# Last layer of a graph network: the fetch's one-hot on VectorE from a 16-bit table, and the eight products by head as one instruction

## What was changed

The row of destinations is loaded as 16-bit numbers relative to the window (`dst_rel`, a table that earlier layers already use, ordered by tile) in place of 32-bit node numbers. The one-hot `at` is one VectorE compare of that row with the partition's number; before, ScalarE made it in two passes (`act_match_at`: a square, then relu(1 - square) with a reordering). The compare for group g + 2 stands on VectorE behind the products of group g. The eight products by head, one instruction each, are one instruction over tile, head and channel.

```diff
-    row = [k.sb(f"w3_row{b}", [P, GROUP], I32, ctx) for b in range(2)]
+    row = [k.sb(f"w3_row{b}", [P, GROUP], F16, ctx) for b in range(2)]
...
-    off, act_step = k.sb("w3_off", [P, TILES, P], F32, ctx), k.sem("w3_act")
...
-            sp.dma_start(row[b][:], row_d[g].partition_broadcast(P)).then_inc(loaded[b], 16)
+            sp.dma_start(row[b][:], t.dst_rel[bass.ds(g, 1), :].rearrange("g n -> (g n)").partition_broadcast(P)).then_inc(
+                loaded[b], 16)
...
+        def match_at(b, turn):
+
+            dve.wait_ge(loaded[b], turn * (16 * LOADS))
+            dve.tensor_scalar(at[b][:].rearrange("p u e -> p (u e)"), row[b][:], t.lane[:, 0:1], None,
+                              ALU.is_equal).then_inc(at_done, 1)
+
+        match_at(0, 1)
+        match_at(1, 1)
         match_of(0, 0)
...
-                for h in range(HEADS):
-                    ins_ = dve.tensor_tensor(m[:, :, h * D:(h + 1) * D], x[:, :, 0:D],
-                                             over(m[:, :, HEADS * D + h:HEADS * D + h + 1], [P, TILES, D]), ALU.mult)
-                ins_.then_inc(msg_done, 1)
+                dve.tensor_tensor(m[:, :, 0:HEADS * D].rearrange("p u (h d) -> p u h d", d=D),
+                                  over(x[:, :, 0:D].unsqueeze(2), [P, TILES, HEADS, D]),
+                                  over(m[:, :, HEADS * D:W].unsqueeze(3), [P, TILES, HEADS, D]),
+                                  ALU.mult).then_inc(msg_done, 1)
+                match_at(b, i + 2)
                 dve.wait_ge(mm_done, g + 1)
                 match_of(g + 1, 1 - b)
...
-        match_at(0, 0, 1)
-        act.wait_ge(at_done, 1)
-        match_at(1, 1, 1)
         weights(0, 0)
         with act.Fori(0, NITER - 1) as i:
             for b in range(2):
-                act.wait_ge(at_done, i * 2 + (b + 2))
-                match_at(i * 2 + (b + 2), b, i + 2)
                 weights(i * 2 + (b + 1), 1 - b)
                 sums(i * 2 + b, b)
-        act.wait_ge(at_done, NG)
-        match_at(NG, 0, NITER + 1)
         weights(NG - 1, 1)
```

More of the change, by code:

```diff
@@ L2634, in l3_edges_windows @@
     block = Path()
-    row_d = ins["dst_idx"].rearrange("(g n) -> g n", n=GROUP)
     @block.sync
```

## The program it belongs to

```python
xp = (x @ W_gat).reshape(n, H, C)
alpha = jax.nn.leaky_relu(a_src[src] + a_dst[dst], NEG_SLOPE)
m = jax.ops.segment_max(alpha, dst, num_segments=n)
ea = jnp.exp(alpha - m[dst])
denom = jax.ops.segment_sum(ea, dst, num_segments=n)
attn = ea / (denom[dst] + 1e-16)
msg = xp[src] * attn[..., None]
out = jax.ops.segment_sum(msg, dst, num_segments=n)
```

## Where the time went without the edit

| | us |
|---|---|
| median of 3 runs | 4211.62 (4203.57 to 4215.48) |
| the profiled execution | 4207.02 |
| its span | 4205.4 |
| the last layer's edge loop in it | 3604 to 3998 |
| busy in that loop: PE / PEld / DVE / ACT / POOL | 283.40 / 225.81 / 232.78 / 315.56 / 42.52 |
| granted TensorE clock in the loop | 0.83 |
| the three short score steps (L2690, L2691, L2692), mean | 0.211, 0.225, 0.220 |
| exponential (L2709) and copy of the sums (L2714), mean | 0.545, 0.427 |

### One profiled run, no edit

How to read it: one execution, slowest core, us unless ns; L and a number is a source line. 1 busy time by engine, 2 the same in 40 slices (tenths; PEclk the granted TensorE clock), 3 DMA queues, 4 the chain that set the end, 5 groups by cost and what they waited for, 6 DMA issues and landing times. The chain is left out here.

```text
span 4205.4 us, 92185 instructions
## 1 busy us (share of the span) xinstructions
PE 2917.0 (69%) x31194; PEld 2068.0 (49%) x31194; DVE 3204.3 (76%) x7054; ACT 1214.5 (29%) x1767; POOL 2094.5 (50%) x1599
## 2 busy tenths in 40 slices
PE   3688788877088878787878277773588886577734
PEld 3677677767044544444444277772122221455532
DVE  2799999999388888888888376762699997455533
ACT  1122222222011111121111011111455554687811
POOL 0488888888133443344334188882666665011100
PEclk9988988998588888888888598885899998788855
DMA  3544444444411111111111654442422223433310
GB/s 39 102 60 60 60 60 60 62 62 57 67 18 20 18 21 20 20 18 20 20 21 18 63 74 69 69 66 25 69 66 61 66 65 52 114 86 89 89 37 5
DMA packets 415710, 217.50 MB, mean 52 GB/s; under 512 B 328872, under 2 KB 364552, under 8 KB 415636
## 3 DMA queue, kind: packets, MB, share of 16 engines
q1 hardware_dynamic: 281060, 167.00, 16.5%
q0 software_dynamic: 134608, 50.03, 15.0%
HBM read 174.64 MB, written 42.21 MB: 52 GB/s over the span
## 5 line engine op out<-in xcount | busy, mean ns | idle before, releaser
L706 POOL DMA_INDIRECT l_src<-w_rows_s,w_to x416 | 767.6, 1845 | 160.6 <-issue 106.0
L1561 PE MATMUL w_pg<-w_wa,w_featT 128*128 128x384 f32 x1672 | 744.6, 585 | 1.6 <-ACT w_featT L1511 0.7
L838 PE MATMUL w_p_g<-h2p,w_oh 128*128 128x96 bf16 x10600 | 552.7, 219 | 171.7 <-DVE w_oh L720 171.7
L838 PEld LDWEIGHTS w_p_g<-h2p,w_oh 128*128 128x128 bf16 x10600 | 528.1, 106 | 207.5 <-DVE w_oh L720 206.2
L720 DVE TENSOR_SCALAR w_oh<-w_row_s,node_id 128x1024 bf16<-128x1024 f16 x1325 | 549.0, 481 | 9.2 <-DMA w_emb<-in_embU 9.2
L2304 POOL DMA_INDIRECT m_xg<-t_x,m_idx x432 | 407.9, 944 | 273.4 <-DMA m_row<-in_dst_idx 144.5
L2354 DVE TENSOR_REDUCE m_red<-m_ps 128x1 f32<-128x1024 f32 x416 | 494.3, 1219 | 14.2 <-issue 8.9
L1445 DVE TENSOR_TENSOR w_prod<-w_pg,hid 128x768 f32<-128x768 f32 x416 | 395.8, 951 | 108.9 <-PE w_pg L1561 100.9
L1351 POOL DMA_INDIRECT w_xg<-t_x,w_idx x424 | 407.7, 962 | 136.2 <-issue 133.8
L1850 POOL DMA_INDIRECT l_src<-w_rows,w_to x208 | 400.3, 1925 | 105.8 <-issue 55.8
L1561 PEld LDWEIGHTS w_pg<-w_wa,w_featT 128*128 128x128 f32 x1672 | 347.8, 227 | 187.7 <-issue 65.8
(11 more groups left out here) (300 smaller groups left out, 4071.4 us busy)
## 6 DMA issues: line engine op xcount, KB each, us to landing
m_row<-in_dst_idx SPq DMA_DIRECT2D x55, 512.0 KB
w_row_s<-src_row SPq DMA_DIRECT2D x108, 256.0 KB
w_row_d<-dst_rel SPq DMA_DIRECT2D x108, 256.0 KB
w_row<-in_dst_idx SPq DMA_DIRECT2D x54, 512.0 KB
w_row<-dst_rel SPq DMA_DIRECT2D x54, 256.0 KB
w_feat<-in_edge_feat SPq DMA_DIRECT2D x54, 128.0 KB
m_xg<-t_x,m_idx POOLq DMA_INDIRECT x432, 2.4
l_dst<-w_rows POOLq DMA_DIRECT2D x52, 132.0 KB, 3.2
```

The costliest lines, as they stand in the source:

```text
L706: pool.indirect_dma_start(out=t.l0_src[n][:], out_offset=bass.IndirectOffsetOnAxis(ap=to[b][:, u:u + 1], axis=0), in_=rows_s[b][:, u, :], ...
L838: mm = pe.matmul(p_g[b][:, u, :], oh[c][:, j, u * P:(u + 1) * P], t.h2p[:, c * BC + j].rearrange("p a d -> p (a d)"), start=False, stop=False)
L1561: mm = pe.matmul(p_g[u % 2][:, h, 0:HALF], featT[nth % 2][:, u * P:(u + 1) * P], wa[:, 3 * h:3 * h + 3].rearrange("k m w c -> k (m w c)"), ...
```

## A guess before measuring

ScalarE was taken to bound the loop before, VectorE's cycle interlocked with TensorE after: 52 x (7.58 - 5.75) = 95 us saved, plus 5 at the start, so 4211.6 - 95 - 5 = 4112 us, range 4085 to 4148.

## Measured

The edit saved 3.2% of the run time.

| us | before | after |
|---|---|---|
| median of 3 runs | 4211.62 | 4074.75 (4073.09 to 4081.1) |
| the profiled execution, its span | 4207.02, 4205.4 | 4081.1, 4079.5 |
| blank store issued, where the stage starts | 3585.61 | 3599.57 |
| first products start | 3604.66 | 3614.00 |
| last group's products start | 3994.98 | 3870.08 |

Faster: the ratio is 0.968, 95% interval 0.966 to 0.971, or 137 us between the medians. Read from its own start, the stage took 424.4 us before and 284.9 after, 139.4 less: 134.2 in the 51 steps from the first to the last products (7.65 us per group before, 5.02 after), 4.6 ahead of them and 0.6 behind. In the profiled execution after, the untouched layers ahead took 14.0 us longer, so those two executions lie only 126 us apart.

The account below looks back on a forecast made before the run.

Parts of the forecast that it names:

- ScalarE's 6.9 us of work in order: Last layer's edge loop before: square 1.15, one-hot 4.76, exponential 0.55, copy 0.43 us set the 7.58 us per group.
- The new limit: Edge loop after: VectorE's one-hot, short steps, exponential, products and compare set the pace, 5.55 us per group, taken as 5.75.
- the interlock with TensorE: Edge loop after: VectorE's and TensorE's cycles interlock through products and buffers, so 5.75 us per group instead of 5.55.
- the bare cycle: VectorE's group after: one-hot 1.22, short steps 0.72, exponential with handovers 0.85, products 2.28, compare 0.48, together 5.55 us.
- The exponential with its two handovers about 0.85: Term of VectorE's cycle per group after: ScalarE's exponential plus the handovers to and from it, about 0.85 us.
- all 11 us of the start saved: Ahead of the loop: ScalarE's two one-hots, about 11 us; the range's low end saves all, the forecast half.
- the slow sums in every group: Range's high end: TensorE's sums at 5.42 us in each group, with the 0.75 us fetch 6.17 us.
- the rival with 4290 us: TensorE stays at its lower clock: sums 7.6, fetch 1.5, 9.1 us per group, about 4290 us; chance of slower 0.03.
- The products as one instruction: VectorE in the edge loop: eight products per head become one of 2,048 elements, 2.28 us against 2.77.
- The start of the stage: Ahead of the loop: half of the 11 us of ScalarE's two one-hots saved, 5 us, as blank stores run there too.

## Review

### Why the kernel got faster, and why the prediction fell short

**The main cause.** Of the 137 us nearly all is the end of one ScalarE pass: the one-hot of the fetch, whose 4.76 us per group came from writing 1,024 results in another order than it read them. With the one-hot left on ScalarE, but made from the tile-ordered 16-bit table, that pass took 1.06 us and the kernel 0.968 of its time before, the same as the whole change (0.968). With the merged products alone it took 0.997, with the compare on VectorE and the table alone 0.972. The engine was not the point; the order of the table was. Part of this gain came by way of TensorE's clock, as told below. The halved row load relieved no wait of the kernel before, where ScalarE waited for no load once the loop ran. Whether the new pace could be held without it is not shown, since every run with the new order also had the 16-bit rows: rows of 32 bits at 4.90 us per group would need about 137 GB/s by estimate (0.67 MB per group), and the kernel before never moved more than 134 in a 5 us stretch of its loop.

The Trainium skill has a rule of this kind for memory in "Advanced Engine Details and Errata", section "SBUF Cachelines": accesses that each fall into another 16-byte line pay a penalty. The 4.76 against 1.06 us agree with it in kind, with results 256 bytes apart against results side by side; the page gives no figure for it, and no run here shows that the lines are the reason.

**What bounds the loop before: right in the engine, wrong in the chain.** The prediction took ScalarE's 6.9 us of work in order as the pace of 7.58 us per group. The trace shows a chain over two groups, 14.8 or 15.9 us in turn: products 2.77, sums 5.4 or 6.5, copy, square, one-hot, exponential. One of the two one-hots was hidden behind products and sums. The merged products alone bore this out: they take 0.48 us less, and that kernel was 14 us faster (8 to 19 by its interval), as when they count once in two groups (26 x 0.48 = 12) and not in every one (25).

**The new limit: right.** It named VectorE's cycle of one-hot, scores, exponential, products and compare. Putting the eight products back into the changed kernel lengthened the steady group from 4.90 to 5.38 us, the 0.48 of the products to the hundredth, while TensorE's gap grew from 0.51 to 0.99.

**The size of that cycle: the step that failed.** The prediction wrote 5.55 us and raised it to 5.75 for the interlock with TensorE; the loop took 5.02 on the mean, 4.90 in the steady part. The missing 0.73 us, times 52, are 38 us, as much as the distance from 4112 to 4074.75. Of it, 0.65 us lie in the bare cycle (the first two points), the rest in the allowance for the interlock:

- "The exponential with its two handovers about 0.85" took 0.43 us. The 545 ns read from the profile held time of the one-hot pass ahead of it on ScalarE: the exponential's bar began 0.5 us before that pass ended, and closed 0.05 us after it. Behind an idle engine it shows 256 ns. With the merged products alone, the long pass still there, it showed 546; in the three other kernels tried, with a short pass or none, 253 to 256. The term was 0.42 us per group too long: 0.29 by the exponential (545 against 256 ns) and 0.13 by the two handovers (0.30 taken, 0.17 measured).
- The durations were added as if each instruction waited for the end of the one ahead. On VectorE the next starts about 0.08 us before it: 2.21, 0.40 and 1.13 us from start to start where the bars show 2.29, 0.48 and 1.22. Together 0.24 us.
- The 0.2 us added for the interlock were 0.12 on the mean, so this allowance was 0.08 too long. In all the 0.12 are 6 us, and some 5 of them lie in the first six steps, where the first sums took 6.77 us and VectorE waited 1.74 us for them and, some groups on, 1.76 us for a row load.

The range does not follow from its own description either. VectorE's bare cycle (5.55 us) with all 11 us of the start saved gives about 4095 us, not 4085, and the slow sums in every group (6.17 us) with nothing saved at the start about 4138, not 4148; no term stands for the ten us at either end.

**TensorE's clock: the bound that moved.** The range's high end took the slow sums, 5.42 us, in every group, and the rival with 4290 us took TensorE at its lower level throughout. The change shortened TensorE's idle time (2.13 us ahead of the fetch and 2.24 behind it, once in two groups) to 0.56 us on the mean ahead of each group's sums. The granted clock rose from between 0.79 and 0.87 to 1.00, and every sum in the steady part took 3.80 us. Here the shorter gaps went with a clock that came back, and the prediction priced only the opposite. It is also part of how the pass's end paid: the slow sums, about 6.0 us on the mean of the two lengths, stood on the chain once in two groups, 2.2 us above 3.80, so that 26 x 2.2 = 57 of the 137 us came through the clock by this estimate. No run changes the clock alone.

**The products as one instruction: right.** The estimate from 256 and 1,024 elements was 2.28 us; it took 2.29. The Trainium skill, "VectorE: DVE Perf Modes", section "The TRN2 errata — SBUF-src ops pay a fixed extra latency per instruction", has (N + 151) / 0.96 ns for a 32-bit addition of two tensors, 2291 for 2,048 elements; the trace agrees with 2291. **The start of the stage: right,** 5 us forecast and 4.6 measured; the prediction halved the 11 us because the blank stores run there too, and beside those stores VectorE indeed stood 6.98 us ahead of its second compare until the second row load had landed.

**What stays open.** With the compare left out of the loop the group took 4.70 us, not 4.50. Waits of VectorE, mostly for late row loads, make up most of the difference (0.14 us per group). GpSimd's adding DMAs, one behind the other at 0.85 + 3.87 us, have nearly the same period, but no copy of ScalarE waited for them; whether they slow the row loads is open. Whether rows of 32 bits in the new order would do is open too.

### What to carry to other kernels

Before an operation is moved to another engine, see whether it is slow there or only in the order in which it writes: here 4.76 us became 1.06 on the same engine once the table came in the order wanted. When a chain is priced for a kernel to come, take an instruction's cost from where its engine stood idle before it, and sum starts, not durations: a bar that begins before the one ahead ends carries that one's time. Then look what the shorter gaps do to TensorE's clock, since a limit computed at the old clock may be gone.

### What the runs showed of the hardware

- ScalarE, 128 x 1,024 from 32-bit to 16-bit, written in order: 1.057 us; written with neighbouring results 256 bytes apart: 4.76 us.
- ScalarE's exponential of 128 x 64 shows 256 ns behind an idle engine and 545 behind that long pass, with its end 0.05 us after the pass's.
- TensorE's granted clock in the loop was 0.79 to 0.87 with gaps of 2.13 and 2.24 us around the fetch once in two groups, and 1.00 with gaps of 0.56 us on the mean ahead of each group's sums, and also with 0.99.
